# Set-up stages as pieces of the first loop's program, and the output weight's halves on ScalarE and VectorE, in a two-layer transformer kernel

### What is the reference?

```python
x = x + tanh(g_xattn[0]) * L0_xattn(layernorm(x), ctx, causal, padding, Wq, bq, Wk, bk, Wv, bv, Wo, bo)
x = x + tanh(g_ffn[0])   * L0_ffn(layernorm(x), w_up, w_down)
x = x + tanh(g_xattn[1]) * L1_xattn(layernorm(x), ctx, ln_w, ..., wproj, ...)
x = x + tanh(g_ffn[1])   * L1_ffn(layernorm(x), Wr, Win, Wout)

# L0_xattn: q = X @ Wq.T + bq (32 heads of 8); k, v from ctx (8 groups);
#   softmax(q k / sqrt(8), causal and padding masks) v, then @ Wo.T + bo
# L0_ffn: Hadamard transform, 8-bit activations, ternary weights
#   scale = mean(|w|); wq = clip(round(w / scale), -1, 1) * scale
# L1_xattn: 16 heads of 128, 8 groups; FP8-rounded inputs; q, k layernormed per head;
#   self attention and attention over ctx (128 rows a batch);
#   out = einsum('bsi,oi->bso', clip_fp8(cat / smooth), wproj) * scales   # wproj: 256 x 4096
# L1_ffn: 8 experts, top 2
```

### Which lines change?

`prepare_common` becomes `common_tiles`, which only allocates, and the two blocks ahead of layer 0's loop are gone: their work becomes pieces (`begin`, `weights`, `blocks`, `ready`, `rest`) put into the loop's program at given places, each with semaphores of its own. Batch 0 of x is loaded by itself, ahead of the weights; the other 15 batches follow in three loads behind the first weights. ScalarE issues part of the loads (gates, `bq`, `bk`, `bo`, `in_scales`, the feed-forward weights, `wo` and the small ones of layer 1). The clearing of `k_blocks` and `q_rows` is written on an f32 view. In layer 1's opening the high half of the output weight is a ScalarE copy and the low half a VectorE subtraction, at new places in the orders, and SyncE issues the context of batch 1 after the fourth load of the output weight and not after the eighth. The diff is cut; the removed weight loads are those that come back in the new pieces.

```diff
-def prepare_common(nc, a):
+def common_tiles(nc):
...
-    loaded, made, cast, gated = (nc.alloc_semaphore(n) for n in ("common_loaded", "ident_made", "common_cast", "gates_made"))
-    with nc.Block() as block:
-        @block.sync
-        def _(e):
-            for q in range(4):
-                e.dma_start(t["x"][:, 4 * q:4 * q + 4, :],
-                            a["x"][4 * q:4 * q + 4].rearrange("b p d -> p b d")).then_inc(loaded, 16)
-
-        @block.gpsimd
-        def _(e):
-            e.memset(t["ident"][:, :], 0.0).then_inc(made, 1)
-            e.wait_ge(made, 1)
...
-        @block.scalar
-        def _(e):
-            for n, g in enumerate((a["g_xattn"], a["g_ffn"])):
-                e.dma_start(t["gates"][:, 2 * n:2 * n + 2],
-                            g.unsqueeze(0).to_broadcast([P, 2])).then_inc(loaded, 16)
-            e.wait_ge(loaded, 96)
-            e.activation(t["gates"][:, :], t["gates"][:, :], ACT.Tanh).then_inc(gated, 1)
-            e.wait_ge(gated, 1)
+    t["number"] = number
     return t
+
+
+def make_constants(e, t, made):
+
+    e.memset(t["ident"][:, :], 0.0).then_inc(made, 1)
+    e.wait_ge(made, 1)
+    e.affine_select(out=t["ident"][:, :], in_=t["ident"][:, :], compare_op=ALU.not_equal, fill=1.0,
+                    base=0, pattern=[[-1, P]], channel_multiplier=1)
+    e.memset(t["half"][:, :], -0.5)
+    e.memset(t["eps"][:, :], EPS).then_inc(made, 1)
+    e.wait_ge(made, 2)
+
+
+def make_more_constants(e, t, made):
...
-    early, late, wdone, summed = (nc.alloc_semaphore(n) for n in ("w0_early", "w0_late", "w0_done", "w0_sum"))
-    small = nc.alloc_semaphore("w1_small")
-    with nc.Block() as block:
-        @block.sync
-        def _(e):
-            e.dma_start(bq[:, :], a["bq"]).then_inc(early, 16)
...
-            e.wait_ge(wdone, 16 * (2 + KD + G0))
-
-        @block.gpsimd
-        def _(e):
-            e.memset(kb[:, :, :, :, :].rearrange("p s g r t -> p (s g r t)"), 0.0)
-            e.memset(v1[:, :, :, :].rearrange("p s g o -> p (s g o)"), 0.0)
-            e.drain()
-            e.memset(v1[:, :, :, HD0:HD0 + 1].rearrange("p s g o -> p (s g) o"), 1.0)
-            e.drain()
-
-        @block.vector
-        def _(e):
-            e.memset(qT[:, :, :, :].rearrange("p s h t -> p (s h t)"), 0.0)
-            e.memset(kT[0:TOP, :, :, :].rearrange("p s g t -> p (s g t)"), 0.0)
-            e.memset(kT[TOP:ROWS0, :, :, :].rearrange("p s g t -> p (s g t)"), UP)
-            e.tensor_scalar(minus[:, :], ident[:, :], MASKED, None, ALU.mult)
-            e.wait_ge(early, 16 * 7)
...
+    made, x_first, x_rest, gates_in, gated = (nc.alloc_semaphore(n) for n in ("made", "x_first", "x_rest", "gates_in", "gated"))
+    w_first, w_mask, late, small = (nc.alloc_semaphore(n) for n in ("w0_first", "w0_mask", "w0_late", "w1_small"))
+    ready, blocks, summed = (nc.alloc_semaphore(n) for n in ("w0_ready", "w0_blocks", "w0_sum"))
+    W_FIRST, W_MASK, LATE = 16 * (3 + KD + 1 + G0), 16 * 5, 16 * (3 + P // HD0)
 
     s = Pieces(nc)
     S, ST, O, X, F0, F1 = psum[0:2], psum[2:4], psum[4], psum[5], psum[6], psum[7]
 
+
+
+    @s.piece("begin", "sync")
+    def _(e):
+        e.dma_start(x[:, 0:1, :], a["x"][0:1].rearrange("b p d -> p b d")).then_inc(x_first, 16)
+        e.dma_start(wq[:, :, :], a["WqT"].rearrange("(k p) n -> p k n", p=P)).then_inc(w_first, 16)
+
+    @s.piece("weights", "sync")
+    def _(e):
+        e.dma_start(wv[:, :, :], a["WvT"].rearrange("(k p) n -> p k n", p=P)).then_inc(w_first, 16)
+        for k in range(KD):
+            one_head = a["WkT"].rearrange("(k p) (g r d) -> r k p g d", p=P, r=R0, d=HD0)[0][k]
+            e.dma_start(wk[:, k, :].rearrange("p (g d) -> p g d", g=G0), one_head).then_inc(w_first, 16)
+        e.dma_start(bv[:, :], a["bv"].unsqueeze(0).to_broadcast([P, G0 * HD0])).then_inc(w_first, 16)
+        for b0, b1 in ((1, 4), (4, 10), (10, 16)):
+            e.dma_start(x[:, b0:b1, :], a["x"][b0:b1].rearrange("b p d -> p b d")).then_inc(x_rest, 16)
+        e.dma_start(causal8[:, :], a["causal"]).then_inc(w_mask, 16)
+        e.dma_start(pad8[:, :, :], a["padding"].unsqueeze(0).to_broadcast([P, B, P])).then_inc(w_mask, 16)
+        e.dma_start(padT8[:, :], a["padding"].rearrange("b t -> t b"), allow_slow_non_contiguous=True).then_inc(w_mask, 16)
+
+    @s.piece("blocks", "sync")
+    def _(e):
+        e.wait_ge(blocks, 1)
+        e.wait_ge(ready, 3)
+
+    @s.piece("begin", "scalar")
+    def _(e):
+        for n, g in enumerate((a["g_xattn"], a["g_ffn"])):
+            e.dma_start(gates[:, 2 * n:2 * n + 2], g.unsqueeze(0).to_broadcast([P, 2])).then_inc(gates_in, 16)
+        e.dma_start(bq[:, :], a["bq"]).then_inc(w_first, 16)
+        for g in range(G0):
+            e.dma_start(bk[g * HD0:(g + 1) * HD0, :], a["bk"][g % 4 * GP:g % 4 * GP + HD0, g // 4:g // 4 + 1],
+                        allow_slow_non_contiguous=True).then_inc(w_first, 16)
+        e.dma_start(bo[:, :], a["bo"].unsqueeze(0).to_broadcast([P, D])).then_inc(w_mask, 16)
+        e.dma_start(t["insc"][:, :, :], a["in_scales"].rearrange("(k p) n -> p k n", p=P)).then_inc(w_mask, 16)
+
+        e.wait_ge(gates_in, 32)
+        e.activation(gates[:, :], gates[:, :], ACT.Tanh).then_inc(gated, 1)
+
+    @s.piece("weights", "scalar")
+    def _(e):
+        e.dma_start(wraw[:, 0, :].rearrange("p (k n) -> p k n", k=KD),
+                    a["w_upT"].rearrange("(k p) n -> p k n", p=P)).then_inc(late, 16)
+        e.dma_start(wraw[:, 1, :].rearrange("p (k n) -> p k n", k=KF),
+                    a["w_downT"].rearrange("(k p) n -> p k n", p=P)).then_inc(late, 16)
+        e.dma_start(had2[:, :], a["had128"]).then_inc(late, 16)
+
+    @s.piece("rest", "scalar")
+    def _(e):
+        for n in range(P // HD0):
+            rows = slice(n * HD0, (n + 1) * HD0)
+            e.dma_start(wo[rows, :, :], a["WoT"].rearrange("h p r o -> r p h o")[n % R0][rows]).then_inc(late, 16)
+        e.dma_start(t["lnw"][:, :], a["ln_w"]).then_inc(small, 16)
+        e.dma_start(t["lnb"][:, :], a["ln_b"]).then_inc(small, 16)
+        e.dma_start(t["wsc"][:, :], a["w_scales"].unsqueeze(0).to_broadcast([P, 5])).then_inc(small, 16)
+        e.dma_start(t["psc"][:, :], a["proj_in_scale"].unsqueeze(0).to_broadcast([P, 1])).then_inc(small, 16)
+        e.dma_start(t["hln"][:, :], a["head_ln"]).then_inc(small, 16)
+        e.dma_start(t["smooth"][:, :], a["smooth"]).then_inc(small, 16)
+
+    @s.piece("begin", "gpsimd")
+    def _(e):
+        make_constants(e, t, made)
+
+    @s.piece("blocks", "gpsimd")
+    def _(e):
+        e.memset(kb[:, :, :, :, :].rearrange("p s g r t -> p (s g r t)").bitcast(F32), 0.0).then_inc(blocks, 1)
+        make_more_constants(e, t, made)
+        e.memset(v1[:, :, :, :].rearrange("p s g o -> p (s g o)"), 0.0).then_inc(blocks, 1)
+        e.wait_ge(blocks, 2)
+        e.memset(v1[:, :, :, HD0:HD0 + 1].rearrange("p s g o -> p (s g) o"), 1.0).then_inc(blocks, 1)
+        e.wait_ge(blocks, 3)
+
+    @s.piece("ready", "gpsimd")
+    def _(e):
+        e.wait_ge(ready, 2)
+
+    @s.piece("begin", "tensor")
+    def _(e):
+        e.wait_ge(made, 2)
+
+    @s.piece("ready", "tensor")
+    def _(e):
+        e.wait_ge(w_first, W_FIRST)
+        e.wait_ge(ready, 1)
+
+    @s.piece("begin", "vector")
+    def _(e):
+        e.memset(kT[0:TOP, :, :, :].rearrange("p s g t -> p (s g t)"), 0.0)
+        e.memset(kT[TOP:ROWS0, :, :, :].rearrange("p s g t -> p (s g t)"), UP)
+        e.wait_ge(x_first, 16)
+
+    @s.piece("rest", "vector")
+    def _(e):
+        e.wait_ge(x_rest, 16 * 3)
+
+    @s.piece("ready", "vector")
+    def _(e):
+        e.wait_ge(w_first, W_FIRST)
+        e.tensor_scalar(wq[:, :, :], wq[:, :, :], HD0**-0.5, None, ALU.mult)
+        e.tensor_scalar(bq[:, :], bq[:, :], HD0**-0.5, None, ALU.mult).then_inc(ready, 1)
+        e.wait_ge(w_mask, W_MASK)
+        e.wait_ge(gated, 1)
+        e.wait_ge(made, 2)
+        e.tensor_scalar(minus[:, :], ident[:, :], MASKED, None, ALU.mult)
+        e.tensor_scalar(gbo[:, :], bo[:, :], gates[:, 0:1], None, ALU.mult)
+        e.tensor_copy(causal[:, :], causal8[:, :])
+        e.tensor_copy(causal_b[:, :], causal8[:, :])
+        e.tensor_copy(pad[:, :, :], pad8[:, :, :])
+        e.tensor_scalar(pad_key[:, :], padT8[:, :], MASKED, None, ALU.mult)
...
+        e.memset(share[:, :], 1.0 / HD1).then_inc(ready, 1)
+        e.memset(qT[:, :, :, :].rearrange("p s h t -> p (s h t)").bitcast(F32), 0.0).then_inc(ready, 1)
...
@@ -937,8 +981,16 @@
         return [step for i in range(first, last) for step in turn(owner, i // 2, (i % 2,)) if 0 <= step[1] < B]
 
     def starting(owner, last):
-        steps = []
+        steps = [("begin",)]
         for step in some(owner, -B, last):
+            if (owner, *step) in (("sync", "CT", 1, 1), ("scalar", "P3h", 0, 0)):
+                steps.append(("weights",))
+            if (owner, *step) in (("sync", "INS", 0, 0), ("gpsimd", "P1g", 1, 1)):
+                steps.append(("blocks",))
```

(56 more changed lines are left out.)

### What did one profiled run look like?

The page is one execution under the profiler, slowest core; times in us unless marked ns, Lnnn a source line. Parts: engine busy times, 40 slices in busy tenths (PEclk is TensorE's granted clock), DMA queues, the critical chain, the costliest instruction groups (busy, mean ns, idle before and its releaser), DMA issues. The chain is left out here.

```text
span 1501.7 us, 29815 instructions
## 1 busy us (share of the span) xinstructions
PE 1295.5 (86%) x8847; PEld 950.6 (63%) x8847; DVE 1051.3 (70%) x2336; ACT 914.1 (61%) x3569; POOL 774.3 (52%) x1076
## 2 busy tenths in 40 slices
PE   0599999999982599999999999999999994339991
PEld 0334444444331378888888888888888883339991
DVE  2546666666654588888888888888888877745554
ACT  0135445454552589888888888888888872413330
POOL 2236465554631675666565666566665552733331
PEclk9989999999995799999999999999999996569996
DMA  4343232333201301110011110011110004422325
GB/s 120 71 76 63 62 72 57 69 52 67 44 1 60 100 27 37 35 35 30 5 35 35 35 35 3 32 35 35 36 52 18 2 2 148 146 73 86 93 72 168
DMA packets 134355, 83.50 MB, mean 56 GB/s; under 512 B 67325, under 2 KB 129790, under 8 KB 134272
## 3 DMA queue, kind: packets, MB, share of 16 engines
q1 hardware_dynamic: 130240, 74.05, 19.1%
q0 software_dynamic: 3744, 8.43, 1.5%
q10 hardware_dynamic: 288, 0.00, 0.0%
HBM read 50.01 MB, written 34.00 MB: 56 GB/s over the span
## 5 line engine op out<-in xcount | busy, mean ns | idle before, releaser
L1279 POOL TENSOR_TENSOR head_rstd<-head_rstd,minus_half 128x4 f32<-128x4 f32 x192 | 239.2, 1246 | 15.0
L1269 ACT ACTIVATE squares<-ps 128x128 bf16<-128x128 f32 x768 | 201.8, 281 | 51.6 <-PE ps L1241 39.7
L1241 PE MATMUL ps<-l_wb,xq 128*128 128x512 f16 (+1 forms) x1024 | 211.0, 329 | 13.7 <-ACT headsT L1299 9.1
L1349 POOL TENSOR_TENSOR prob<-prob,rinv 128x512 f32<-128x512 f32 x128 | 135.6, 1059 | 116.2 <-DVE rinv L1344 114.8
L1336 ACT ACTIVATE prob<-ps,nmax 128x128 f32<-128x128 f32 x512 | 182.8, 383 | 13.1 <-DVE nmax L1329 13.1
L1299 ACT ACTIVATE headsT<-ps,l_hln 128x256 f32<-128x256 f32 (+1 forms) x256 | 166.3, 676 | 30.4 <-PE ps L1292 30.4
L1269 ACT ACTIVATION_READ_ACCUMULATOR squares<-ps 128x1 f32 x768 | 162.9, 212 | 0.0
L1285 DVE TENSOR_TENSOR heads_n<-ps,head_rstd 128x512 f32<-128x512 f32 x192 | 131.4, 684 | 41.7 <-POOL head_rstd L1279 41.7
L1241 PEld LDWEIGHTS ps<-l_wb,xq 128*128 (+1 forms) x1024 | 100.9, 99 | 60.3 <-ACT headsT L1299 9.6
L1322 PE MATMUL ps<-headsT 128*128 128x128 f32 x1024 | 135.2, 275 | 0.6 <-DVE probT L1363 0.6
L582 DVE TENSOR_REDUCE nmax<-ps 128x4 f32<-128x512 f32 x128 | 84.8, 682 | 70.7 <-PE ps L575 70.6
(11 more groups left out here) (303 smaller groups left out, 2787.6 us busy)
## 6 DMA issues: line engine op xcount, KB each, us to landing
slots<-blank_slot SPq DMA_DIRECT2D x16, 1161.0 KB, 5.7
taken<-slots SPq DMA_DIRECT2D x23, 258.0 KB, 2.8
w_out_raw<-in_wprojT SPq DMA_DIRECT2D x8, 512.0 KB, 4.3
raw<-in_winT SPq DMA_DIRECT2D x4, 1024.0 KB, 10.2
raw<-in_woutT SPq DMA_DIRECT2D x4, 1024.0 KB, 6.5
back<-picked SPq DMA_DIRECT2D x8, 512.0 KB, 7.3
q_stack<-q_parts SPq DMA_DIRECT2D x48, 64.0 KB
k_blocks<-k_parts SPq DMA_DIRECT2D x192, 16.0 KB
```

The lines of the kernel that those rows point to most:

```text
L1241: last = e.matmul(out, xq[:, k, which, slot_at], weights(k, hl, c0, n), start=(k == 0 and hl == 0), stop=(k == KD - 1 and hl == 1))
L1269: last = e.activation(squares[:, 4 * n + h, :], A[n][:, h * HD1:(h + 1) * HD1], ACT.Square, scale=HD1**-0.5, accum_out=hss[:, 4 * n + h:4 ...
L1279: e.tensor_tensor(hr[:, four], hr[:, four], t["half"][:, four], ALU.pow).then_inc(g_r[n].sem, 1)
L1349: e.tensor_tensor(prob[:, kind, :, :], prob[:, kind, :, :], spread(rinv[:, kind, :], P), ALU.mult).then_inc(g_p[kind].sem, 1)
```

### What were the times without the change?

| what | value |
|---|---|
| time, median of 3 | 1503.33 us (1503.18 to 1505.57) |
| profiled execution, own time | 1503.44 us |
| its span | 1501.7 us |
| TensorE (PE) busy | 1295.5 us (86%) |
| VectorE (DVE) busy | 1051.3 us (70%) |
| ScalarE (ACT) busy | 914.1 us (61%) |
| GpSimd (POOL) busy | 774.3 us (52%) |
| PE busy in tenths, slices 1 to 4 and 12 to 15 of 40 (37.5 us each) | 0, 5, 9, 9 and 8, 2, 5, 9 |
| granted TensorE clock, same slices, in tenths | 9, 9, 8, 9 and 9, 5, 7, 9 |

### Did it help?

Change in run time: -1.7%.

| | before | after |
|---|---|---|
| time, median | 1503.26 us | 1477.53 us (1477.42 to 1478.48) |
| ratio | | 0.9828, 95% interval 0.9811 to 0.9845 |
| span of the profiled execution | 1501.7 us | 1475.8 us |
| PE busy | 1295.5 us | 1295.1 us |
| DVE, ACT, POOL busy | 1051.3, 914.1, 774.3 us | 1045.1, 920.8, 752.8 us |

The kernel is 25.7 us faster (1.7%). 1472 us had been forecast, with a range of 1463 to 1482 us. TensorE does the same work; what fell away is waiting.

What follows compares the result with a forecast made beforehand. TensorE was taken as 86% busy over the span, with the change acting where it idles, at the start and the second layer's beginning. 1503.3 - 20 (start) - 11 (second layer) = 1472 us, range 1463 to 1482 us.

Steps and rivals of the forecast that it cites:

- 20 us for the start: Set-up ahead of layer 0: first value addition at about 23.5 us instead of 43.66 us, 20 us earlier.
- 11 us for the opening: Second layer's opening: 8 us from the context stall, the rest from GpSimd losing eight subtractions; 11 us counted in all.
- the first batch no longer waits for blocks and loads: Start: before, nothing of the first batch began until SyncE issued every set-up load and the block closed; statistics at 35.16 us.
- the masks would land at 17 us: Start: mask loads, queued behind the rest of x, end last before the first value addition, at an estimated 17 us.
- 2.5 and 3.47 us: Start, VectorE behind the mask loads: converting the masks, an estimated 2.5 us, and clearing q_rows, 3.47 us.
- layer 0 would move as a whole: Rest of layer 0: engines run in a fixed order, so it should shift as a whole with the 20 us start gain.
- ScalarE's issuing would cost nothing: Start: ScalarE issues the output weight's 16 loads and more while first batches wait on VectorE; nothing counted.
- batch 0 arrives by itself: Start: batch 0 afterwards arrives by itself, leaving the mask loads as what ends last ahead of the first value addition.
- the stall of 8 us: Second layer: VectorE idles 7.79 us until 520.04 us; context ahead of the last four output weight loads removes it, 8 us.
- GpSimd's relief: Second layer: GpSimd loses eight subtractions, 17 us, an estimated 3 us before head scalings; ScalarE and VectorE work gives some back.

### Why was the prediction right in direction and range, and 5.5 us too optimistic?

**The main cause.** The kernel went from 1503.3 to 1477.5 us because two stretches in which nearly everything waited became shorter: the set-up ahead of layer 0's first batch (14.8 us, of which 12.9 us stayed) and the opening of layer 1's attention (12.0 us). Between them the two kernels ran at the same distance: through the first 13 batches of layer 0 and 63 of the 64 blocks of layer 1's attention.

The forecast was 20 us for the start and 11 us for the opening. The start came 7.1 us short, the opening 1.0 us over, and 1.0 us came at places that the forecast left out, half of it at the end of layer 0, where two kernels with an unchanged layer 0 won it as well. So a part of the closeness is luck: small gains elsewhere made up for 2 of the 7.1 us.

**That the start would gain because the first batch no longer waits for blocks and loads: right.** A block is a stretch of program that all engines must end before any goes on; two of them stood ahead of layer 0. The first value addition, the first step of batch 0 behind everything that the set-up has to deliver, moved from 43.66 to 29.46 us, 14.2 us. With VectorE's preparation put ahead of batch 0's statistics again, and nothing else changed, the addition came at 34.77 us and the kernel took 1483.0 us: 5.3 of the 14.2 us are the 8.5 us chain running beside the loads, net of 2.7 us by which the masks land later with the feed-forward weights sent off ahead of them, and of 0.5 us for batch 1's statistics (8.5 - 2.7 - 0.5 = 5.3). The other 8.9 us (statistics behind everything at 26.26 us there, 35.16 us before) are put down to the joins at the blocks' ends: before, no weight load could be issued until all of x had landed at 12 us, and the batch could not start until SyncE had issued 25 loads that only later work needs, by 33.1 us, when VectorE had been done since 22.5 us. No run takes a block away alone, so this is what is left when the rest is excluded. The second queue is not it: with nearly all loads back on SyncE the addition came at 28.46 us. Batch 0 loaded by itself is not it: without that, 30.29 us. Nor is the clearing on an f32 view: GpSimd was done with its clearing at 19.7 us before, and that of q_rows took 3.47 us both ways. With the blocks kept and the 25 loads moved to ScalarE, 3.1 us were gained.

**That the masks would land at 17 us: wrong, and this step was the miss.** They landed at 22.48 us. The estimate took the landing of x at 11.47 us before and added time for weights, but left out that 1 MB of feed-forward weights would be in flight on ScalarE's queue: with these sent off at 29 us the masks landed at 19.78 us, so they are 2.7 of the 5.5 us. What makes the other 2.8 us is open. The masks' loads were all issued by 12.5 us, one of them in 3.25 us, and the last one landed 10 us later. Their place counts most: issued ahead of the other 15 batches of x, they had landed at 15.66 us, 6.8 us earlier. Behind the masks VectorE needed 6.5 us until the statistics of batch 1, and 0.4 to 0.5 us for those, which the forecast had left out. It had 2.5 and 3.47 us there; with 17 us that makes 23.0 us, and it wrote 23.5 us. The addition came at 29.46 us: 6 of the 20 us are gone by this. Putting the masks first gives only 3.1 us of that back, as VectorE then waits 3.60 us for the rest of x.

**That layer 0 would move as a whole: right but for 1.9 us.** The lead was 14.8 us at the first row maximum and 12.9 us after batch 0. In between TensorE waited 4.14 us for the keys of batch 1 in the kernel after and 3.24 us in the kernel before, since SyncE took longer to issue their loads (2.07 and 1.50 us for two groups of four, 1.39 and 1.39 us before). And both kernels fall to the low clock level after a pause of TensorE; the kernel after stayed there longer (0.50, 0.50 and 0.63 in three stretches of 4 us, against 0.50 and 0.55 in two), with matmuls of 0.63 us where the kernel before already had 0.38 us, which cost 1.0 to 1.1 us. When the speed comes back is in part chance: with the context's order in layer 1 as the only change, layer 0 ran 0.9 us behind the kernel before, and its clock read 0.50 or little more from 54 to 88 us, where the kernel before has it only from 74 to 86 us.

**That ScalarE's issuing would cost nothing: wrong by 2.7 us at the masks, and it gained nothing either.** The output weight's 16 loads did hide, but the feed-forward weights that it sends off ahead of the masks make these land 2.7 us later. With all of its loads but the gates back on SyncE, these weights behind the masks, the addition came 1.0 us earlier and the kernel took 1476.4 us. In the kernel before, with 25 loads moved to ScalarE and the blocks kept, it took 1500.9 us, 3 us less, not the 8.5 us that the issuing alone would make; SyncE's loads became slower to issue beside them, and a landing that had been hidden was waited for. The Trainium skill (DMA: Bandwidth & Descriptors, "Issuing engines are not separate DMA queues") says that DMAs started by scalar, sync or gpsimd run on the same 16 engines and that a second initiator saves only the time to initiate them. The traces agree that the two queues are not apart: in_scales took 4.99 us to issue beside ScalarE's loads and 2.93 us without them. Of the time to initiate, less was saved here than was moved: 3.1 of 9.9 us.

**That the start opens because batch 0 arrives by itself: not the carrier.** With all of x loaded ahead the first statistics came 7.7 us later and the kernel took 1477.7 us, the same. The first batch's chain, done at 18.2 us, has 11 us to spare before the addition.

**That the context ahead of the last loads would take away the stall of 8 us, and GpSimd's relief a few more: right, 12.0 us against 11.** With the context's order alone the opening gained 8.4 us, with the high and low halves of the output weight on ScalarE and VectorE alone 10.1 us. They overlap by 6.5 us, since the halves alone already bring SyncE through its eight loads in 29.20 us instead of 36.02 and cut ScalarE's wait for the context from 9.93 to 0.99 us. The forecast had 8 us for the order and 3 us for what the halves add; measured were 8.4 us and 3.6 us (12.0 - 8.4). By themselves the halves are worth far more than 3 us, which the forecast did not say. One likely reason for the halves' size is in VectorE's timeline of the kernel before, beside GpSimd's:

```profile
494.88 2.01 DVE L1449 CAST w_proj_out<-w_out_raw 128x1024 f16<-128x1024 f32 x1
...
503.53 0.68 DVE L1449 CAST w_proj_out<-w_out_raw 128x1024 f16<-128x1024 f32 x1
...
494.20 2.13 POOL L1454 TENSOR_TENSOR w_proj_out<-w_out_raw,w_proj_out 128x1024 f16<-128x1024 f32 x1
```

The same cast took 0.68 us with GpSimd's subtraction not running and 2.01 us beside it. In the kernel after VectorE's subtraction takes 1.22 us and GpSimd has none. The Trainium skill (SBUF — State Buffer, "SBUF: two separate sides") says that VectorE and GpSimd share a port pair as an exclusive lock, which either a GpSimd operation or a VectorE operation of certain kinds, among them those in a mode with two ports, holds for its whole instruction. The rows agree with it: the slow cast ends at 496.89 us, 0.56 us after the GpSimd instruction (496.33 us), near the 0.68 us that the cast takes alone. How much of the 10.1 us this is, and how much the 17 us of subtractions that GpSimd no longer has, no run here separates.

### What carries over to other kernels?

Where a block joins all engines between set-up and loop, read from the timeline what the first real instruction would need, and let only that hold it; the gain is the chain that then runs beside the loads (5.3 us here) and the joins themselves (up to 8.9 us here). The time is then set by the last load that an in-order engine waits for, so order the loads by when they are needed, and count the bytes ahead of each on every queue: the masks, 16 KB, 256 KB and 2 KB, landed at 22.5 or at 15.7 us by their place among the loads alone. And look for a small load that stands behind a ring of large ones on an in-order engine: it waits for the ring's slowest consumer (here 36 us of loads ahead of one of 128 KB).

### What did the runs show of the hardware that was not expected?

- A DMA-issuing instruction can itself take long. One context load took SyncE 0.40 us to issue at 2.19 us and, as the same line, 7.82 us at 12.65 us, with 331 GB/s moving on the mean of these 7.82 us.
- A second issuing queue did not shorten the start: 1477.5 us with two, 1476.4 us with nearly all on one.
- The clearing of k_blocks on GpSimd took 6.92 us as 96 x 8192 f16 and 3.50 us as 96 x 4096 f32. That of q_rows on VectorE took 3.47 us either way; the trace shows 34x4096 elements of 4 bytes in both kernels.
- Beside a GpSimd instruction of 2.13 us a VectorE cast of 0.68 us took 2.01 us.
- The granted clock of a profile and the matmuls can disagree. With nearly all loads back on SyncE it reads 1.00 from 60 to 72 us, while matmuls of 512 columns take 0.61 to 0.63 us there and 0.38 to 0.39 us from 72.9 us on. In the kernel before they take 0.61 to 0.63 us at 78 to 82 us, where it reads 0.50.
